# L2 and L3 cross attention: key low parts on GpSimd behind its divisions, one reciprocal of four columns a sample

### What does this kernel compute?

```python
# L2 (head size 64); L3 is alike with head size 16 and biases on q, k, v
q = heads(x @ Wq)
k = heads(context @ Wk)
v = heads(context @ Wv)
scores = jnp.einsum('bhid,bhjd->bhij', q, k) * scale
attn = jax.nn.softmax(scores, axis=-1)
out = jnp.einsum('bhij,bhjd->bhid', attn, v)
return out @ Wo + bo
```

### What does the change do?

The low parts of the keys are made by GpSimd, where they stand behind the divisions of the sample two before. The totals of a sample lie in four adjacent columns, and one reciprocal turns them all, where there was one for each column. Its place in VectorE's order is behind the low parts of the weights of the sample before (for the first sample, behind its maxima).

```diff
@@ -248,7 +248,7 @@
     ("arc_roots", "sigmoids", "film_pieces"),
     ("mask_ready", "masked", "experts_added"),
     ("gain_ready", "queries_low", "row_maxima", "slot_rows"),
-    ("keys_low", "line_maximum", "query_squares"),
+    ("line_maximum", "query_squares"),
     ("totals", "maximum_everywhere", "queries_spread_dve", "logits_biased"),
     ("values_low", "last_variance", "own_weights"),
     ("weights_low", "last_normal", "values_scaled"),
@@ -276,7 +276,7 @@
     ("query_norm", "low_pieces", "spread_by_pool"),
     ("last_rstd", "laid_by_pool"),
     ("rooms_cleared", "by_sine"),
-    ("context_rstd", "regrouped_pool"),
+    ("context_rstd", "regrouped_pool", "keys_low"),
     ("keys_norm", "queries_spread"),
     ("hidden_weights0", "expert_weights0"),
     ("hidden_weights1", "expert_weights1"),
@@ -2929,7 +2929,8 @@
     m.keys = [c.part(CK) for _ in range(2)]
     m.values = [c.part(CW - CK) for _ in range(2)]
     m.p = [c.spare(G) if i < 3 else c.spare_next(G) for i in range(2 * RAW_R)]
-    m.stat = [(c.tmp(1), c.tmp(1)) for _ in range(2 * RAW_R)]
+    m.most, m.totals = c.tmp(2 * RAW_R), [c.tmp(RAW_R) for _ in range(2)]
+    m.stat = [(m.most[:, i:i + 1], m.totals[i // RAW_R][:, i % RAW_R:i % RAW_R + 1]) for i in range(2 * RAW_R)]
     m.pt = [[c.part(RAW_R * P) for _ in range(2)] for _ in range(2)]
     m.pt_last = [c.single(RAW_R * P) for _ in range(2)]
     m.pc = [c.tmp(RAW_H * P).rearrange("p (h n) -> p h n", h=RAW_H) for _ in range(2)]
@@ -3061,18 +3062,13 @@
             i = RAW_R * s + r
             v.wait_ge(at("scores", i), at("weights_divided", i - 8))
             v.e.tensor_reduce(m.stat[i % 8][0], B[r][:, :G], AX, ALU.max, negate=True).then_inc(*v.did("maximum"))
-        for r in range(RAW_R):
-            i = RAW_R * s + r
-            total = m.stat[i % 8][1]
-            v.wait_ge(at("exponentials", i))
-            v.e.reciprocal(total, total).then_inc(*v.did("totals"))
-
-    def keys(s):
-        k = m.keys[s % 2]
-        v.wait_ge(at("keys_high", s))
-        for rows, columns in ((P, slice(CT0, CT1)), (m.second_rows, slice(CT1, CK))):
-            v.e.tensor_tensor(k.low[:rows, columns], m.ctx[s % 3][:rows, columns], k.high[:rows, columns].bitcast(F32), ALU.subtract
-                              ).then_inc(*v.did("keys_low"))
+        if not s:
+            totals(s)
+
+    def totals(s):
+        total = m.totals[s % 2]
+        v.wait_ge(at("exponentials", RAW_R * s + RAW_R - 1))
+        v.e.reciprocal(total, total).then_inc(*v.did("totals"))

     def weights_to_keys(s):
         for k, bank in enumerate(RAW_BANKS):
@@ -3083,6 +3079,8 @@
             else:
                 row = m.pt_last[s % 2][LOW_WEIGHT]
                 v.e.tensor_tensor(row, B[bank][LOW_WEIGHT], row.bitcast(F32), ALU.subtract).then_inc(*v.did("weights_low"))
+        if s + 1 < NB:
+            totals(s + 1)

     def finish(t, half):
         if not half:
@@ -3104,12 +3102,10 @@
         row = high[LOW_ROW, m.last]
         v.e.tensor_tensor(row, raw[LOW_ROW, m.last], row.bitcast(F32), ALU.subtract).then_inc(*v.did("values_low"))

-    for s in range(2):
-        keys(s)
     project(0)
     for half in range(2):
         turn(0, half)
-    raw_steps(maxima, weights_to_keys, turn, finish, products, project, keys, values,
+    raw_steps(maxima, weights_to_keys, turn, finish, products, project, nothing, values,
               lambda t: leave_tile_dve(c, t, early=0))


@@ -3119,10 +3115,23 @@
     for room in rooms + [v.low[:, m.last] for v in m.values]:
         g.wait_ge(g.last())
         g.e.memset(room.bitcast(F32), 0.0).then_inc(*g.did("rooms_cleared"))
-    for i in range(RAW_R * NB):
-        p, total = m.p[i % 8], m.stat[i % 8][1]
-        g.wait_ge(c.at("totals", i))
-        g.e.tensor_scalar(p, p, total, None, ALU.mult).then_inc(*g.did("weights_divided"))
+
+    def keys(s):
+        k = m.keys[s % 2]
+        g.wait_ge(c.at("keys_high", s))
+        for rows, columns in ((P, slice(CT0, CT1)), (m.second_rows, slice(CT1, CK))):
+            g.e.tensor_tensor(k.low[:rows, columns], m.ctx[s % 3][:rows, columns], k.high[:rows, columns].bitcast(F32), ALU.subtract
+                              ).then_inc(*g.did("keys_low"))
+
+    for s in range(2):
+        keys(s)
+    for s in range(NB):
+        for i in range(RAW_R * s, RAW_R * s + RAW_R):
+            p, total = m.p[i % 8], m.stat[i % 8][1]
+            g.wait_ge(c.at("totals", s))
+            g.e.tensor_scalar(p, p, total, None, ALU.mult).then_inc(*g.did("weights_divided"))
+        if s + 2 < NB:
+            keys(s + 2)
     leave_pool(c)
```

### Where does the old version spend its time?

One profiled execution on the slowest core, in us unless ns is written; L12 is line 12 of the kernel. 1 busy time (PEld: TensorE's weight loads), 2 busy tenths in 40 slices (PEclk: granted clock), 3 DMA queues, 4 the chain that ended last, 5 costly groups with the idle time before them and its releaser, 6 DMA issues.

```text
span 3097.8 us, 45959 instructions
## 1 busy us (share of the span) xinstructions
PE 2582.2 (83%) x18425; PEld 1875.7 (61%) x18425; DVE 1783.8 (58%) x4211; ACT 1041.5 (34%) x2389; POOL 517.6 (17%) x532
## 2 busy tenths in 40 slices
PE   6999898899999788886479959999964898986783
PEld 3666556544488677554368847878733777754542
DVE  4555434476511586738731136766577777769756
ACT  2333211133210133223411115554441556524344
POOL 3222200000031100002020023322201333311000
PEclk8989897899999787988689989999986999998786
DMA  3101000222120232000087621111002111100000
GB/s 120 27 22 27 8 27 1 87 68 71 59 74 28 76 116 70 1 3 0 2 343 259 241 80 55 55 47 47 29 0 103 56 61 63 48 31 3 4 0 14
DMA packets 46582, 187.83 MB, mean 61 GB/s; under 512 B 6401, under 2 KB 20129, under 8 KB 41761
## 3 DMA queue, kind: packets, MB, share of 16 engines
q1 hardware_dynamic: 44832, 180.70, 17.1%
q0 software_dynamic: 1536, 4.20, 0.4%
HBM read 174.61 MB, written 9.18 MB: 59 GB/s over the span
## 4 chain that ended last, share of the span: by engine, by line
PE 66%; DVE 19%; ACT 7%; issue 5%; POOL 2%; DMA 1%; DVEq 0%; SPq 0%; POOLq 0%; ACTq 0%
PE bank L522 54%; PE bank L2998 2%; PE bank L532 1%; ACT weights L3027 1%; PE bank L662 1%; PE bank L980 1%; PE bank L2044 1%; DVE L_xattn_scratch L1987 1%; DVE L_xattn_scratch L1985 1%; PE bank L1298 1%; PE bank L4055 1%; DVE stats L599 1%; PE bank L3186 1%; ACT L_xattn_scratch L1029 1%; DVE L_xattn_parts L3384 1%
## 5 line engine op out<-in xcount | busy, mean ns | idle before, releaser
L522 PE MATMUL bank<-L_xattn_parts 128*128 128x258 f32 (+1 forms) x2304 | 416.0, 335 | 28.4 <-DVE L_xattn_parts L3384 12.8
L522 PEld LDWEIGHTS bank<-L_xattn_parts 128*128 128x128 f32 x2304 | 344.8, 193 | 84.0 <-issue 43.0
L3125 POOL TENSOR_SCALAR weights<-weights,L_xattn_scratch 128x257 f32<-128x257 f32 x256 | 234.4, 934 | 487.9 <-DVE L_xattn_scratch L3068 487.9
L522 PE MATMUL bank<-L_ffn_scratch,weights 128*128 128x512 f32 (+2 forms) x548 | 233.3, 585 | 0.0
L522 PE MATMUL bank<-L_ffn_scratch 128*128 128x128 f32 (+4 forms) x1396 | 211.7, 306 | 11.7 <-DVE L_ffn_scratch L3648 10.7
L522 PEld LDWEIGHTS bank<-L_ffn_scratch 128*128 128x128 f32 (+3 forms) x1396 | 177.2, 184 | 39.9 <-issue 17.3
L3027 ACT ACTIVATE weights<-bank,L_xattn_scratch 128x257 f32<-128x257 f32 x256 | 118.2, 473 | 200.6 <-DVE L_xattn_scratch L3063 200.6
L522 PE MATMUL bank<-weights,L_xattn_scratch 128*128 128x512 f32 (+2 forms) x420 | 173.5, 560 | 13.9 <-DVE L_xattn_scratch L1181 10.8
L522 PEld LDWEIGHTS bank<-L_ffn_scratch,weights 128*128 128x128 f32 (+1 forms) x548 | 103.9, 199 | 128.9 <-issue 128.6
L522 PE MATMUL bank<-L_ffn_more_parts,L_ffn_parts 128*128 128x512 f32 x768 | 176.5, 392 | 0.0
L522 PE MATMUL bank<-L_xattn_scratch 128*128 128x64 f32 (+3 forms) x928 | 154.2, 320 | 25.3 <-ACT L_xattn_scratch L1035 16.5
(11 more groups left out here) (511 smaller groups left out, 4907.7 us busy)
## 6 DMA issues: line engine op xcount, KB each, us to landing
L_ffn_scratch<-in_s_Wgu SPq DMA_DIRECT2D x23, 2144.0 KB, 8.4
L_xattn_scratch<-in_ctx SPq DMA_DIRECT2D x54, 579.0 KB, 3.7
weights<-in_s_eW SPq DMA_DIRECT2D x32, 512.0 KB, 3.8
L_xattn_scratch<-in_ctx_twice SPq DMA_DIRECT2D x22, 579.0 KB, 3.8
XN<-in_s_eW SPq DMA_DIRECT2D x32, 256.0 KB, 2.7
L_xattn_scratch<-in_ctx SPq DMA_DIRECT2D x32, 193.0 KB, 2.4
weights<-in_ctx_twice SPq DMA_DIRECT2D x10, 579.0 KB, 3.8
weights<-in_ctx SPq DMA_DIRECT2D x10, 579.0 KB, 3.7
```

Source lines behind the costliest of these rows:

```text
L522: done = pe.e.matmul(out, lhsT=l, rhs=r, start=first and i == 0, stop=stop and i == n - 1)
L3125: g.e.tensor_scalar(p, p, total, None, ALU.mult).then_inc(*g.did("weights_divided"))
```

### What were the times without the change?

| | |
|---|---|
| median of 3 runs | 3098.39 us (3092.77 to 3098.83) |
| profiled execution | 3099.12 us, span 3097.8 us, mean granted clock 0.887 |
| TensorE matmul busy | 2582.2 us, 83% of the span |
| VectorE busy | 1783.8 us, 58%, 4211 instructions |
| ScalarE busy | 1041.5 us, 34% |
| GpSimd busy | 517.6 us, 17%, 532 instructions |
| divisions (L3125, GpSimd) | 256, first at 1856.9 us, last at 2716.6 us |

### Faster or slower?

The edit hardly moved the run time (+0.41%).

| | before | after |
|---|---|---|
| median | 3096.2 us (10 runs) | 3106.64 us (10 runs, 3103.62 to 3120.49) |
| ratio after to before | | 1.0041, 95% interval 1.0029 to 1.0052 |
| profiled execution, span | 3097.8 us | 3102.3 us |
| VectorE busy | 1783.8 us | 1735.9 us |
| GpSimd busy | 517.6 us | 608.7 us |

The account below looks back on a forecast made before the run. TensorE was taken as nearly always busy in both cross-attention blocks, pausing where the softmax chain is late. Closing 48 x 0.35 = 17 us of pauses, with nothing counted for the later reciprocal, gave 3081 us, range 3064 to 3104.

Parts of the forecast that it names:

- The maxima can come up to 0.8 us earlier: Both cross-attention blocks: less VectorE work ahead of the maxima closes 0.35 us pauses in 48 of 64 samples, 17 us.
- the two meet: Steady samples: divisions ending about 2569.6 and transposes begun at 2568.79 meet with maxima 0.8 us earlier; cost counted as nothing.
- TensorE waits 0.8 us more in 32 samples: Samples following another without a pause: if maxima don't come earlier, 26 us of waits in all, about 3115 us.
- The way to the other side: Divisions set the pace in a ring of about 7.5 us: about 3115 us; slower by over 0.2% given 0.16.
- GpSimd has room for the keys: Key subtractions on GpSimd take 1.3 to 1.9 us behind 3.66 us of divisions, inside 7.45 us; needed two samples later.
- The joining of the four reciprocals: VectorE ahead of the maxima: four reciprocals of 0.16 us each, with waits between them, become one.

Follow-up runs that it names:

- changed kernel, second profile: The changed kernel measured once more beside the kernel before: 3114.51 us against 3097.31 us, ratio 1.0065; its profiled execution took 3099.40 us.
- the five other kernels: Kernel before; keys alone on GpSimd (0.992); joined reciprocal behind its maxima with keys on GpSimd (0.9939); changed kernel with last reciprocal early (1.002); joined reciprocal alone (1.0005).

### Why was the prediction wrong?

The forecast was 3081 us, 17 us faster. The kernel became 10.4 us slower, and 17.2 us on a second chip.

**The main cause.** The reciprocal of the totals was moved behind the low parts of the weights of the sample before. The reciprocal stood 5.0 us behind the start of its sample's maxima where it had stood 1.5 us behind it, GpSimd's four divisions (3.7 us) started 3.5 us later with it, and TensorE's transposes had to wait for them: 16.4 us of waits in the two blocks, where there were 1.4 us. With this half of the change alone the kernel took 3127.18 us against 3101.83 us; with everything of the change but the reciprocal's place, it took 3080.83 us against 3101.83 us.

**"The maxima can come up to 0.8 us earlier, which closes pauses of about 0.35 us in three of four samples: 17 us."** The gain is real, and that the sum came near it is partly luck. With the keys on GpSimd alone and the reciprocals in their old place, the kernel took 27.0 us less, and the two blocks in its profile 20.8 us less. But the sum counts 48 pauses, and the trace before holds 30 that end with an exponential, 10.4 us in all (23 in front of transposes, 7 in front of the queries); with the keys on GpSimd 3.8 us of them were left. 4.1 us came from shorter waits of L3's queries for the low parts of the weights, and 6.5 us of the 20.8 lie in the first tile of each block, which the sum left out. In L2 a tile of four samples fell from 48.2 to 46.9 us, 0.3 us a sample. The pause that the profile prints before an instruction is not all there was: in the step with a pause of 0.27 us, TensorE came from the start of the scores to the start of the next products in 3.7 us where it had taken 4.2 us.

**"With the maxima 0.8 us earlier the two meet, so I count nothing here."** This is the step that failed: the cost of the later reciprocal was put at nothing. The forecast let the divisions of a sample end 0.8 us behind the point where its transposes had begun, and let maxima that come 0.8 us sooner pay for that. It had the delay right (3.5 us) and the overhang nearly so (0.19 + 0.58 us of waits in one L2 step). What the runs showed in place of nothing: moving the reciprocal behind the low parts of the weights cost some 23 us where VectorE kept the keys (3127.18 against 3101.83 us, less the 2.1 us measured for the joined reciprocal in its old place), and some 31 us where GpSimd had them (21.0 us faster turned into 10.4 us slower); these differences join measurements on different chips. In the profiles' time of the two blocks it is 32.5 us with the keys on VectorE and 24.9 and 29.2 us with the keys on GpSimd, so the earlier maxima paid for a quarter of it at most. In L2's tiles 2 to 7, which ran at full clock in all of these, it is 10.0 and 8.8 us.

Three reasons can be named. First, the same 0.8 us was counted twice: as the relief that gives 17 us and as the slack that pays for the later divisions. Once TensorE runs ahead, it also asks for the divided weights sooner. After the change it was ready for them at 2003.02 us, and the divisions ended at 2004.44 us. In L2's tiles 2 to 7 the whole gain of the keys (286.4 to 278.2 us) was lost again (286.2 us). Second, the maxima did not come 0.8 us earlier. Counted from the start of the scores they came 0.3 us earlier in that step (2.4 us where it had been 2.7), as VectorE's low parts of the values, which stand in front of them, took 0.72 + 0.74 us while GpSimd was at the keys, and 0.55 + 0.42 us before. Over both blocks these took 82.2 us instead of 61.9 us. They took 78.8 us in the kernel with the keys alone on GpSimd too, which still gained 27.0 us, so this is the smaller reason. Third, the meeting was argued for steady samples alone. At the end of each block no scores stand between the products and the last transposes, nothing comes earlier, and most of the delay is seen: 3.1 us of pause in L2, 3.0 us in L3. The last tiles grew from 24.84 to 28.60 us and from 20.50 to 25.90 us (1.4 us of the latter is a lower clock in the products behind the pause); with the last reciprocal alone put back behind the maxima they were 26.01 and 21.42 us.

**"TensorE waits 0.8 us more in 32 samples, 26 us in all, if the maxima don't come earlier: about 3115 us."** The way to the other side was the right mechanism and nearly the right size: with the late reciprocal alone, where the maxima do not come earlier, the kernel was 25.3 us slower. That the size fits so well is partly luck, as 5.8 of its 23.6 us of waits for the divisions stood at the ends of the blocks, which the sum did not have. The sum also slips: 26 us on top of 3098 us are 3124 us and not 3115. In the changed kernel this loss and the gain of the keys stand against each other, and a slower kernel was given a chance of 0.16 only.

**"GpSimd has room for the keys."** Right. A pair of key subtractions took 1.4 us on average and 1.56 us in one step shown, inside the estimate of 1.3 to 1.9 us, and with the keys alone on GpSimd TensorE waited 1.1 us for the divisions in front of the transposes, where it had waited 1.4 us. The joining of the four reciprocals, which the forecast counted as a small gain, moved nothing that can be measured: alone it took 3099.36 us against 3097.31 us, ratio 1.0005 (0.9991 to 1.002).

What stays open is why the medians of the two halves (-27.0 and +25.3 us) add to less than the change measured (+10.4 and +17.2 us). The cause of the loss does not hang on it: with the keys on GpSimd and the reciprocal joined, its place alone decides between faster and slower.

### What carries over to other kernels?

Before moving a small instruction down an engine's order, follow who waits for it to the end: 0.18 us of reciprocal here releases 3.7 us of another engine's work, and its place was worth some 23 to 31 us, where joining four of them in one place moved nothing that could be measured. An earlier start can be spent once, either as shorter pauses or as cover for a later partner. Look at the last step of a loop by itself, since the work that hides a latency in the middle is missing there.

### What did the runs show of the hardware?

GpSimd and VectorE took longer when they ran side by side where VectorE subtracted two operands that both lie in SBUF. With the keys alone on GpSimd, the timeline of one step:

```profile
1999.53 1.44 POOL L3119 TENSOR_TENSOR L_xattn_parts<-L_xattn_scratch,L_xattn_parts 128x258 fp32r<-128x258 f32 x2
2000.21 1.19 DVE L3097 TENSOR_TENSOR L_xattn_parts<-L_xattn_scratch,L_xattn_parts 128x386 fp32r<-128x386 f32 x1
2001.42 0.42 DVE L3099 TENSOR_TENSOR L_xattn_parts<-L_xattn_scratch,L_xattn_parts 32x256 fp32r<-32x256 f32 x1
```

The subtraction of 386 columns took 1.19 us instead of 0.55 us, and the next one, behind GpSimd's work, its usual 0.42 us. Over both blocks the 64 subtractions of this size took 35.2 us before and 44.6 us with the keys on GpSimd. It goes the other way too. In the kernel with the late reciprocal alone, the divisions ran beside VectorE's keys and values:

```profile
2004.44 4.38 POOL L3132 TENSOR_SCALAR weights<-weights,L_xattn_scratch 128x257 f32<-128x257 f32 x4 [7.22 <-DVE L_xattn_scratch L3071]
...
2004.99 0.75 DVE L3077 TENSOR_TENSOR L_xattn_parts<-L_xattn_scratch,L_xattn_parts 128x258 fp32r<-128x258 f32 x2
```

Four divisions took 4.38 us, and 3.66 us where nothing stood against them; the mean of all 256 was 1003 ns in this kernel and 934 ns before. The low parts of the weights, with one operand in a PSUM bank, took 1.29 us a pair in every kernel. The Trainium skill, "SBUF — State Buffer", section "Who interferes with whom", says that a VectorE instruction with two SBUF inputs contends with a GpSimd instruction that reads SBUF, and that the first to issue blocks the other. That the two contend, these traces confirm. The second half they do not settle: the first division (from 2004.44 us, 0.93 us) and the first key subtraction (from 2004.99 us, 0.42 us) ran beside each other and both took their usual time, while the second division, from 2005.35 us, took 1.66 us.

Pauses of TensorE at a block's end were mostly followed by a lower clock. In L3's last tile the granted clock fell behind the 3.0 us of waits for the divisions. The stretch that holds most of the 28 products behind them, after the change:

```profile
2721.00:2730.00 9.00, 8.59 (x33) 6.67 (x31) 3.04 (x5) 2.58 (x5) 1.10 (x2) 0.81 0.00 0
```

and with the last reciprocal early, where the transposes waited 0.6 us:

```profile
2723.00:2732.00 9.00, 8.17 (x72) 6.65 (x74) 3.60 (x6) 2.63 (x5) 1.52 (x2) 1.00 0.00 0
```

The columns are the stretch, its length, the busy time and instructions of PE, PEld, DVE, ACT and POOL, the granted clock (1.00 is 2.4 GHz), the DMA share and GB/s. The 28 products took 8.14 us at a mean clock of 0.81, a mix of the levels of 2.4 and 1.2 GHz, and 6.71 us at 1.00, 1.4 us less. In L2 the same pause of 3.1 us had no such end: there they took 6.74 us. All profiles together, by the end of a block:

| waits for the divisions in the last tile | 28 products, us |
|---|---|
| changed kernel: L2 3.1 us, L3 3.0 us | 6.74, 8.14 |
| changed kernel, second profile: L2 3.1 us, L3 3.0 us | 6.75, 7.43 |
| late reciprocal alone: L2 3.1 us, L3 2.7 us | 7.25, 8.16 |
| the five other kernels, 0 to 0.9 us at each end | last tile's clock 1.00 in all ten |

So the clock fell at four of the six ends with about 3 us of waits, and at none of the ten with less. That speaks for the pause as a cause, but the pause alone does not decide it, and what does is not shown.
